# Projections' rests, second values, the first exponentials and the last batch's tail in another order

**Profiler page.** The page is one execution under the profiler, slowest core; times in us unless marked ns, Lnnn a source line. Parts: engine busy times, 40 slices in busy tenths (PEclk is TensorE's granted clock), DMA queues, the critical chain, the costliest instruction groups (busy, mean ns, idle before and its releaser), DMA issues.

```text
span 259.3 us, 8419 instructions
## 1 busy us (share of the span) xinstructions
PE 218.2 (84%) x3237; PEld 148.6 (57%) x3241; DVE 184.6 (71%) x831; ACT 174.6 (67%) x300; POOL 154.0 (59%) x203
## 2 busy tenths in 40 slices
PE   4996776989789978987987899698788977899994
PEld 4753343556566545755744566476566753489754
DVE  6878995758957575798637179867896899659332
ACT  5586448779888878777876567777675973944440
POOL 8153305788788677468977644888754883021063
PEclk9999799999999999999999799999999997999998
DMA  5756643350362054004304310440000500001012
GB/s 147 188 135 170 178 113 92 94 146 16 104 169 64 18 132 117 4 25 129 99 15 111 104 37 6 124 124 9 4 5 0 162 8 3 1 0 43 0 43 81
DMA packets 26258, 19.56 MB, mean 75 GB/s; under 512 B 4453, under 2 KB 26090, under 8 KB 26218
## 3 DMA queue, kind: packets, MB, share of 16 engines
q1 hardware_dynamic: 24770, 18.88, 26.5%
q10 hardware_dynamic: 1448, 0.14, 0.4%
HBM read 3.42 MB, written 1.05 MB: 17 GB/s over the span
## 4 chain that ended last, share of the span: by engine, by line
PE 46%; DVE 27%; ACT 16%; issue 8%; DMA 1%; ACTq 1%; DVEq 0%
DVE masked_s L1443 9%; ACT pe_ring L1089 6%; PE acc L648 6%; PE sc L629 5%; PE acc L491 4%; PE misc L364 4%; PE sc L470 4%; PE sc L451 3%; PE acc L506 3%; PE sc L433 2%; PE acc L518 2%; PE misc L527 2%; PE misc L550 2%; PE sc L666 2%; ACT pl_ring L1096 1%
## 5 line engine op out<-in xcount | busy, mean ns | idle before, releaser
L1443 DVE CUSTOM_DVE_ANT_0 masked_s<-sc,mask_band 128x192 bf16<-128x192 f32 x192 | 56.9, 352 | 22.2 <-PE sc L433 21.9
L1089 ACT ACTIVATE pe_ring<-sc 128x1024 f32<-128x1024 f32 x56 | 57.4, 1025 | 14.0 <-PE sc L451 13.7
L941 POOL TENSOR_SCALAR_AFFINE_SELECT pe_ring<-pe_ring 128x512 f32<-128x512 f32 x48 | 30.5, 636 | 28.6 <-ACT pe_ring L1089 28.4
L1096 ACT ACTIVATE pl_ring<-sc 128x1024 f32<-128x1024 f32 x32 | 32.8, 1024 | 13.7 <-PE sc L470 13.6
L949 POOL TENSOR_SCALAR_AFFINE_SELECT pl_ring<-pl_ring 128x1024 f32<-128x1024 f32 x32 | 34.9, 1091 | 9.4 <-ACT pl_ring L1096 9.4
L491 PE MATMUL acc<-pe_ring,v 128*32 128x128 f32 x896 | 36.5, 281 | 0.0
L943 POOL TENSOR_SCALAR_AFFINE_SELECT pe_ring<-pe_ring 128x512 f32<-128x512 f32 x48 | 30.5, 635 | 0.0
L491 PEld LDWEIGHTS acc<-pe_ring,v 128*32 128x32 f32 x896 | 21.3, 110 | 8.8 <-issue 2.5
L451 PE MATMUL sc<-stack 64*128 64x128 bf16 x448 | 22.3, 218 | 3.9 <-DVE maxc L1443 3.9
L451 PEld LDWEIGHTS sc<-stack 64*128 64x128 bf16 x448 | 12.9, 94 | 17.8 <-issue 17.1
L433 PE MATMUL sc<-stack 64*64 64x192 bf16 x384 | 17.4, 257 | 4.6 <-DVE maxc L1443 3.4
(11 more groups left out here) (195 smaller groups left out, 465.1 us busy)
## 6 DMA issues: line engine op xcount, KB each, us to landing
stack<-parts SPq DMA_DIRECT2D x96, 128.0 KB, 2.5
stack<-zeros SPq DMA_DIRECT2D x11, 128.0 KB, 2.9
rest<-L_attn_x SPq DMA_DIRECT2D x4, 256.0 KB, 3.8
out<-phi_q SPq DMA_DIRECT2D x4, 256.0 KB, 2.3
xn_all<-L_attn_x SPq DMA_DIRECT2D x3, 256.0 KB, 4.6
w<-L_attn_W SPq DMA_DIRECT2D x2, 256.0 KB, 3.1
xn_all<-L_attn_x SPq DMA_DIRECT2D x4, 64.0 KB, 1.9
stack<-c_cols SPq DMA_DIRECT2D x16, 16.0 KB
```

Source lines behind the costliest of these rows:

```text
L941: pool.affine_select(out=prev, in_=prev, pattern=[[0, 4], [-1, C]], compare_op=ALU.is_gt, fill=0.0, base=0, channel_multiplier=1)
L1089: nc.scalar.activation(dst, src, ACT.Exp).then_inc(sc_free(use), 1)
L1096: nc.scalar.activation(pl_ring[:, lt % RL, :], sc_of(use)[:, :], ACT.Copy).then_inc(sc_free(use), 1)
L1443: ins = nc.vector.tensor_tensor_reduce(out=masked_s[:, g % 2, o:o + w], in0=sc_of(use)[:, o:o + w], in1=mask, scale=1.0, scalar=2 * NEG, o ...
```

**Starting point.**

| | us |
|---|---|
| median of 3 runs (lowest to highest) | 264.34 (261.51 to 265.69) |
| the profiled execution, its time and its span | 261.06, 259.3 |
| TensorE busy | 218.2 (84%) |
| VectorE busy | 184.6 (71%) |
| ScalarE busy | 174.6 (67%) |
| GpSimd busy | 154.0 (59%) |

**Reference program.**

```python
xn = _layernorm(x)                                   # of the raw input
# inside the block, on xn:
y = _ln(xn, g1, b1)
attn_out = _swa(y, Wqkv_a, bqkv_a, Wp_a, bp_a)       # softmax(q k^T) v, keys of the last 128 tokens
ssm_out = _linattn(y, Wqkv_s, bqkv_s, Wo_s, bo_s)    # (elu(q)+1)(elu(k)+1)^T, causal, over its row sum
x1 = xn + (attn_out + ssm_out) @ Wo + bo
h = _ln(x1, gm, bm)
block = x1 + gelu(h @ W1 + b1m) @ W2 + b2m           # W1 is 128 x 512
ffn = fake_quant_fp8(xn) @ fake_quant_fp8(weight).T + bias   # scales from the largest magnitudes
out = x + block + ffn
```

**Change tried.** On the vector engine, in batches 1 to 3, `window_rest` and the second `values` go to the head of their slot, before the turns' normalisation and the maxima, and `elu_end` of the keys goes behind the maxima. The exponentials of tiles 0 and 1 are made a slot earlier, and slot 1 has none. The scale factors and the quantisation of the weight are done in slot 55 in place of slots 50 and 53. A one-element Gelu is put on ScalarE in slot 55, and the first two Gelus move from behind the loop into slot 56. Of the last batch, the turn of the hidden input goes between the halves of the contraction before, and contraction, addition and store are done in two halves of the tokens.

```diff
--- before.py
+++ after.py
@@ -76,12 +76,14 @@
     KEEP_AT = {-7: 2, -6: 2, -5: 3, -4: 3, -2: 3, -1: 3, 0: 2, 1: 2}
 
     AMAX_AT = (B - 1) * NT + 1
-    QUANT_W_AT, TURN_W_AT = NTILE - 3, NTILE
+    QUANT_W_AT, TURN_W_AT = NTILE - 1, NTILE
     QUANT_AT = [NTILE - 1, NTILE, NTILE + 1]
     STATS_AT = [(B - 1) * NT, (B - 1) * NT + 5, (B - 2) * NT + MIX_AT + 1]
     ROOT_AT = NTILE - 5
     NORM_AT = [NTILE - 3, NTILE - 1]
     EXPAND_AT = {NTILE - 1: (0, 0), NTILE: (0, 1)}
+
+    EXP_AT = {-1: 0, 0: 1, 1: None}
     RE = 4
     RL = 3
 
@@ -651,6 +653,21 @@
                 if half:
                     ins.then_inc(acc_full, 1)
 
+            def contract_last():
+
+                b = B - 1
+                for half in range(2):
+                    wait_sc_drained(pe, ("w1", b, half))
+                    for z in range(2):
+                        a = acc_of(("w2", b, z)) if half else open_acc(("w2", b, z))
+                        for n in (2 * z, 2 * z + 1):
+                            for k in (2 * half, 2 * half + 1):
+                                ins = nc.tensor.matmul(a[:, n * C:(n + 1) * C], hid[b % 3][:, k, n * C:(n + 1) * C],
+                                                       w2[:, k, :], start=(k == 0 and n == 2 * z), stop=(k == FC - 1),
+                                                       skip_group_check=True)
+                        if half:
+                            ins.then_inc(acc_full, 1)
+
             def keep_going(n):
 
                 for _ in range(n):
@@ -692,10 +709,13 @@
             values(0, 1)
             pe.wait_ge(const_ready, 3)
             for s in range(-LEAD, END + 1):
-                if 0 <= s < NTILE:
-                    exp_scores(s)
+                g = EXP_AT.get(s, s)
+                if s >= 0 and g is not None and g < NTILE:
+                    exp_scores(g)
                 if s + LEAD < NTILE:
                     max_scores(s + LEAD)
+                if s == -1:
+                    exp_scores(g)
 
                 for b in range(B):
                     for m in range(N):
@@ -769,15 +789,14 @@
             expand(2, 1)
             turn_quantised(3)
             contract(2, 0)
+            turn_hidden_in(3)
             contract(2, 1)
-            turn_hidden_in(3)
             feed(1)
             expand(3, 0)
             feed(2)
             expand(3, 1)
             feed(3)
-            contract(3, 0)
-            contract(3, 1)
+            contract_last()
 
         @block.sync
         def _(sp):
@@ -865,11 +884,17 @@
             for b in range(B):
                 sp.wait_ge(lo_ready[b], B)
                 sp.dma_start(skip[b][:, :].rearrange("p (n d) -> p n d", n=N), x_dram[b]).then_inc(x_reloaded, 16)
-            for b in range(B):
+            for b in range(B - 1):
                 wait_acc_drained(sp, ("w2", b))
                 sp.dma_start(out_dram[b], o_sb[b % 2][:, :].rearrange("p (n d) -> p n d", n=N)).then_inc(stored[b % 2], 16)
-            for k in range(2):
-                sp.wait_ge(stored[k], 16 * (B // 2))
+            b = B - 1
+            for z in range(2):
+                wait_acc_drained(sp, ("w2", b, z))
+                sp.dma_start(out_dram[b][:, 2 * z:2 * z + 2, :],
+                             o_sb[b % 2][:, 256 * z:256 * z + 256].rearrange("p (n d) -> p n d", n=2))\
+                    .then_inc(stored[b % 2], 16)
+            sp.wait_ge(stored[0], 16 * 2)
+            sp.wait_ge(stored[1], 16 * 3)
 
         @block.gpsimd
         def _(pool):
@@ -1248,8 +1273,9 @@
                             save_columns(b * N + m)
                 for b in range(1, B):
                     prepare(b, s - (b - 1) * NT)
-                if 0 <= s < NTILE:
-                    exp_tile(s)
+                g = EXP_AT.get(s, s)
+                if g is not None and 0 <= g < NTILE:
+                    exp_tile(g)
                 for b in range(B):
                     for m in range(N):
                         if s == b * NT + CT_AT[m] + 1:
@@ -1281,7 +1307,11 @@
                 if s == NORM_AT[1]:
                     norm_hidden(1)
 
-            gelus(0, 0)
+                    act.wait_ge(warm_set, 2)
+                    nc.scalar.activation(warm[:, :], warm[:, :], ACT.Gelu).then_inc(warm_set, 1)
+                if s == NTILE:
+                    gelus(0, 0)
+
             save_acc(B * N - 1)
             quantised_turned(0)
             gelus(0, 1)
@@ -1414,18 +1444,24 @@
                 for i in (QS, KS):
                     if s == PREP[i] + 1:
                         elu_begin(b, i)
-                    if s == PREP[i] + 3:
+                    if s == PREP[i] + 3 and i == QS:
                         elu_end(b, i)
-                for k in range(2):
-                    if s == PREP[f"v{k}"] + 1:
-                        values(b, k)
+                if s == PREP["v0"] + 1:
+                    values(b, 0)
                 if s == PREP["kv"] + 1:
                     states(b)
 
-            def prepare_rests(b, s):
+            def prepare_first(b, s):
+
                 for i in (KA, QA):
                     if s == PREP[i] + 1:
                         window_rest(b, i)
+                if s == PREP["v1"] + 1:
+                    values(b, 1)
+
+            def prepare_rests(b, s):
+                if s == PREP[KS] + 3:
+                    elu_end(b, KS)
                 for i in (QS, KS):
                     if s == PREP[i] + 4:
                         phi_rest(b, i)
@@ -1570,10 +1606,19 @@
                     dve.wait_ge(stored[b % 2], 16 * (b // 2))
                 dve.wait_ge(skip_ready, b + 1)
                 dve.wait_ge(acc_full, b + 1)
-                nc.vector.tensor_tensor(o_sb[b % 2][:, :], acc_of(("w2", b))[:, :], skip[b][:, :], ALU.add)\
-                    .then_inc(acc_free(("w2", b)), 1)
+                if b < B - 1:
+                    nc.vector.tensor_tensor(o_sb[b % 2][:, :], acc_of(("w2", b))[:, :], skip[b][:, :], ALU.add)\
+                        .then_inc(acc_free(("w2", b)), 1)
+                    return
+                for z in range(2):
+                    part = slice(256 * z, 256 * z + 256)
+                    dve.wait_ge(acc_full, b + 1 + z)
+                    nc.vector.tensor_tensor(o_sb[b % 2][:, part], acc_of(("w2", b, z))[:, part], skip[b][:, part], ALU.add)\
+                        .then_inc(acc_free(("w2", b, z)), 1)
 
             for s in range(-LEAD, END + 1):
+                for b in range(1, B):
+                    prepare_first(b, s - (b - 1) * NT)
                 for b in range(B):
                     for m in range(N):
                         if s == b * NT + NAT_AT[m] + 1:
@@ -1622,11 +1667,11 @@
                 if s == AMAX_AT + B + 3:
                     wait_misc_full(dve, "amb")
                     nc.vector.reciprocal(amb[:, :], misc_of("amb")[:, 0:2]).then_inc(misc_free("amb"), 1)
+                if s == QUANT_W_AT:
                     wait_misc_drained(dve, "amb")
                     step(nc.vector.tensor_scalar(fscale[:, :], amb[:, :], FP8_MAX, None, ALU.mult))
                     step(nc.vector.reciprocal(finv[:, :], fscale[:, :]))
                     step(nc.vector.tensor_tensor(dequant[:, :], finv[:, 0:1], finv[:, 1:2], ALU.mult))
-                if s == QUANT_W_AT:
                     quantise(wq[:, :], wf[:, :], fscale[:, 1:2], P, wq_ready)
 
                 tokens = slice(0, (B - 1) * N)
```

**After the run.** Change in run time: -3.1%.

The changed kernel takes 255.02 us (median of 4 runs, 254.07 to 256.05); the kernel before, over its 4 runs, 265.01 us (261.51 to 266.55). The ratio is 0.9693 with a 95% interval of 0.9647 to 0.9739, 8.1 us off the 264.3 us that the prediction started from. It is not the quotient of the two medians, because some executions of a kernel fall in a slower state and ratios here compare the fast ones only. The profiled execution took 254.71 us, with a span of 253.0 us against 259.3 before, at a mean granted clock of 0.985 against 0.978.

What follows compares the result with a forecast made beforehand. TensorE, busiest at 218.2 of 259.3 us and working in program order, was taken to bound the kernel, so its waits count. 2.7 + 1.0 + 3.7 + 0.3 = 7.7 us off 264.3 gives 256.6 us, between 252.0 and 261.0.

Steps and rivals of the forecast that it cites:

- The head of the slot: Middle of the call, batches 1 to 3: half of 5.4 us of TensorE waits for rests and values saved, 2.7 us.
- The entry of the tail: Weight's quantisation behind the normalisation and table load into idle time: 4.5 us, less about 0.8 held back, 3.7 us.
- 4.5 us of gains: Tail entry: normalisation wait of 2.4 us, slow matmuls after it and exposed table load, counted together before the deduction.
- the table load's 1.28 us: Tail entry: the load between TensorE's finished expansion and the first gelu moves into idle time.
- the 0.8 us that the later token quantisation was to hold back: Tail entry: token quantisation, now later on the vector engine, takes back about 0.8 us of the 4.5 us.
- The start: First slots: one exponential leaves the slot where the linear scores waited 1.3 us for it; 1.0 us saved, an estimate.
- The end: Last batch: last addition (0.69 us for all tokens) and its store halved, 0.3 us saved; second half waits for a bank.
- The strongest way to the other side: Rests wait for ScalarE's high part ahead of the maxima: nine slots longer by up to 0.75 us, 6.8 us; 267 us.
- The 4.0 us set against it: Gain counted from the rest of the change against the 6.8 us loss in the slots, giving 267 us.

**Why the prediction was right, and which of its steps were not.**

By the ratio of 0.9693 the time fell by 8.1 us where 7.7 us was forecast, and 255.0 us lies in the range of 252 to 261 us. The main cause is two gains of 3.6 us each, both of them waits of TensorE for the vector engine, which works through its list in order. Made alone, the new order inside the slots took the kernel to 0.9833 of its time before and the change at the entry of the tail to 0.9843; together that is 0.968. That the sum came so near is partly luck: one term was 0.9 us too small and another 0.8 us too large.

- The head of the slot (rests and second values ahead of the maxima), forecast at 2.7 us, an estimate of half the waits that would go. Too small: with the vector engine's order alone changed, the kernel took 257.92 us, ratio 0.9833, and the stretch from the exponential scores of tile 2 to those of tile 50 took 151.37 us in place of 154.98, 3.6 us less. The mechanism held: the waits for the rest (2.3 us) and for the second values (3.1 us) disappeared, and part came back in front of the next work on the vector engine, 2.6 us at the normalised tiles and 0.8 us at the maxima. The count missed two things: the rests had held up another turn as well (0.8 us), and TensorE's waits for exponentials fell by 0.8 us too. 7.0 us gone less 3.4 us back is the 3.6 us.
- The entry of the tail, from tile 54's exponential scores to the first product of batch 1's MLP, forecast at 3.7 us: 3.6 us in the changed kernel, 16.85 us before and 13.29 us after. Made alone it brought the kernel to 258.4 us, ratio 0.9843, with 4.0 us less in this stretch. With only the weight's quantisation moved the stretch was 3.1 us shorter, with only the Gelu table and the first Gelus moved 0.9 us. So the vector engine's queue was the larger part: moving 3 us of quantisation behind a normalisation of 0.8 us took away a TensorE wait of 2.4 us and with it the lower clock behind it, under which four matmuls took 2.81 us and now take 1.96. With the quantisation alone moved, the way from the turn to columns, which had waited for the normalisation, to that first product was 7.64 us in place of 8.73, beside the wait itself. In the 4 us from the first of those matmuls on, all four kernels that moved the quantisation ran at 1.00 and all four that did not at 0.57 to 0.60.
- Near as the 3.7 us came, it was put together from terms that did not all hold: 4.5 us of gains were 4.0 us with this part alone; the table load's 1.28 us were worth 0.9 us alone and 0.5 us on top of the weight's move (13.77 us to 13.29, where the vector engine's four operations before it took equally long); and the 0.8 us that the later token quantisation was to hold back did not show, as with this part alone the rest of the tail is as long as before (34.7 us). What took 0.46 us back in the changed kernel was another thing, those four operations, which took 2.61 us in place of 2.15.
- The table load itself took 1.28 us in both kernels; before, TensorE waited behind it, and after, it runs beside TensorE's products. The Trainium skill, ScalarE: Activation LUTs, section "What ACT_TABLE_LOAD costs", gives about 1283 ns for the load and about 1380 ns more for a drain. The load agrees; a gap for a drain is not seen here, since the activation before it ends at 213.70 us, the load starts at 213.72 and the next activation at 215.01. Had that total of 2.66 us been counted, the table would have looked like the main cost of the entry, which the 0.9 us for the move of table and Gelus alone contradicts.
- The start (the first two exponentials a slot ahead), forecast at 1.0 us: 0.2 us. This step failed. It took the wait of 1.3 us in the slot that loses its exponential as gained. With the two exponentials moved alone, the linear scores wait for an exponential one slot sooner (0.75 us) and tile 0's scores wait 1.47 us for the maxima in place of 0.72: there TensorE waits for the vector engine's maxima, and an exponential moved forward mostly moves the wait.
- The end, forecast as 0.3 us won by the halved addition and store: 0.5 us, but by another step, so this term was right in size only by luck. The halves cost 0.2 us: with the last batch whole again, the stretch from its first expansion (the first product of its MLP) to the end took 11.54 us in place of 11.72. The prediction saw that the second half must wait for the bank of the batch before, but gave it no price: the wait is 0.89 us, since that bank is freed only by the addition of the batch before, which itself waits for one of 1.27 us on GpSimd. What won was a step that the prediction left out: the hidden input's turn put between two contractions lets ScalarE copy it meanwhile. TensorE's wait of 0.5 us for that copy is gone, and the stretch from batch 1's first expansion to batch 3's fell from 23.27 to 22.56 us, 0.7 us. It was not tried alone, but each other part was taken away or made alone once: the stretch stayed at 22.56 us with the last batch whole, and at 23.25 to 23.27 us with each of the other three parts alone.
- The strongest way to the other side, maxima late by the rests, was sized at 0.75 us in each of nine slots, 6.8 us. Only six of those slots hold a rest. The vector engine did stand there, and for longer than that: with its order alone changed it waited 10.7 us in six places for ScalarE's high part, where it had waited 0.8 us. It cost TensorE only 0.8 us of waits for the maxima, since the vector engine had been idle for 21.9 us in front of the maxima and now was for 12.8 us. The 4.0 us set against it left out the forecast's own 1.0 us for the start; with it, that way ends at 266 us and not at 267.

The profiled spans fell by 6.3 us, less than the 8.1 us of the ratio. In the trace the changed kernel comes to its first exponential scores 1.6 us later, most of it by a stall of 1.3 us ahead of every changed instruction (told in the last section); the stretches behind it sum to 7.9 us less. What makes the runs of the kernel before spread from 261.5 to 266.6 us is open, as one trace of each kernel was looked at.

**What to carry to other kernels.**

When engines walk through slots in order, look for the short operation that frees a bank and stands behind a long one that nobody waits for soon, and swap them: seven waits of 0.4 to 1.1 us and one of 2.4 us made most of this gain. The engine that is put to wait sooner by it must have idle time to give, as the vector engine had here. Look also at what a wait does to the matmuls behind it: here the lower clock added about 1.1 us to one of 2.4 us. Before halving a last result over two buffers, check when the second buffer comes free, and before pulling work ahead, check which engine sets the pace where it will land.

**What the runs showed of the hardware that was not expected.**

The vector engine lost about 1.3 us near 5.7 us from the start in some kernels, in code that no edit touched. In the changed kernel (start us, us), with what GpSimd did beside it:

```profile
5.46 0.21 DVE L1345 TENSOR_SCALAR rt<-ve 128x8 int32<-128x8 int32 x1
5.70 1.58 DVE L1346 TENSOR_SCALAR rs<-rt 128x8 int32<-128x8 int32 x1
...
5.84 1.41 POOL L930 MEMSET state<- 128x768 f32 x2
```

and in the kernel before:

```profile
5.55 0.20 DVE L1315 TENSOR_SCALAR rt<-ve 128x8 int32<-128x8 int32 x1
5.78 0.21 DVE L1316 TENSOR_SCALAR rs<-rt 128x8 int32<-128x8 int32 x1
...
5.93 1.42 POOL L905 MEMSET state<- 128x768 f32 x2
```

The same operation took 1.58 us with the vector engine's order alone changed, 0.67 us with the table early alone or the exponentials alone, and 0.21 or 0.22 us with the weight later, alone or with the table. With the last batch whole again the operations just before it overlapped a stall of the same size. The first exponential scores came 1.6 us later in the changed kernel; in the two other kernels without a stall they still came 0.4 us later than before. The ends of the delayed operations point to GpSimd, which clears `state` with two instructions there: where the vector engine's operation took 1.58 us it ended at 7.28 us and the second clearing at 7.25; where it took 0.67 us it ended at 6.63 us and the first clearing at 6.60 and 6.61. In the three kernels where it took 0.21 or 0.22 us it had ended within 0.07 us of the first clearing's start. So it looks as if such an operation of the vector engine, when it is caught, waits until GpSimd is through; no run moved the clearing, so that is not shown, and what decides who comes first is open. The edits lie only in other parts of the programs.

TensorE's clock also fell in the middle of every kernel, with no single wait of TensorE over 1.2 us ahead of it and at a place that moved with the edits: the granted clock was 0.65 from 144 to 148 us in the kernel before (0.68 to 0.70 in the three that change only the tail's entry), but 0.63 and 0.64 from 118 to 122 us with the vector engine's order changed and in the changed kernel, 0.50 there with the exponentials moved alone, and 0.57 both from 98 to 102 and from 180 to 184 us with the last batch whole. It cost like amounts: the stretch from tile 32's scores to tile 33's is 5.94 us before and 4.37 us after, and that from tile 24's to tile 26's is 6.17 us before and 7.59 us after. Such a pair looks like a gain and a loss of the change, and nothing here ties it to either.
